# A mixture of experts on one core: the experts' second matrices loaded from another queue, without pacing

## The chip, the cores and the metric

One core of a Trainium2 chip runs the whole program. The metric is the device time in microseconds of one execution; the time of the kernel before is the median of three runs, 293.93 us (292.63 to 295.63). All data are fp32.

## The reference

A small language tower over 16 sequences of 128 tokens with 192 features: an embedding with layer norm, a causal linear attention with 12 heads, and a soft mixture of 64 experts. Only the last of these is touched by the change. Its core is:

```
xs = jnp.einsum('bmd,bmnp->bnpd', xn, d)          # dispatch: one slot per expert and sequence
h  = gelu(jnp.einsum('bnpd,ndh->bnph', xs, w1) + b1)   # w1: 64 x 192 x 768
ys = jnp.einsum('bnph,nhd->bnpd', h, w2) + b2          # w2: 64 x 768 x 192
y  = jnp.einsum('bnpd,bmnp->bmd', ys, c)          # combine, added to h
```

Each expert sees 16 rows only (one slot for each sequence), so the work is mostly the reading of w1 and w2: 64 experts with 576 KB of each, 75.5 MB in all.

## The kernel before

**Tiling.** The experts are taken in pairs (32 pairs), four pairs make a group, and there are eight groups, g = 0 to 7. In SBUF stands a ring of eight slots; a slot holds one pair's w1 (1152 KB, in each partition one unbroken run of 9216 bytes) and one pair's w2 (1152 KB, in each partition two runs of 4608 bytes, one for each expert). Even groups use slots 0 to 3, odd groups slots 4 to 7, so two groups of w1 and two groups of w2 fit at a time. In this text w1(g) and w2(g) are the four pairs of group g.

**Loads before the experts.** During the embedding and the attention SP issues the eight pairs of groups 0 and 1, and pair 8 (the first of group 2) into spare room, from which VectorE copies it into slot 0 (L1215, L1233). So of group 2 three pairs remain to be loaded, of groups 3 to 7 four each.

**The expert loop on TensorE** (L793 to L851) runs in this order for a group: w1 products (48 matmuls, wait for `w1_loaded` of all four slots, and count `w1_used` at their end), the permutation of the group before, six transposes of h, the combine of the group before (32 matmuls in two halves, with waits for VectorE's additions), the b2 product, and the w2 products (24 steps of one bank, L838 to L850, wait for `w2_loaded` of all four slots, count `w2_used`). Group 2 has two combines, and the last group has another order: permutation and combine of group 6 stand ahead of its w1 products, and its w2 products come in two halves (t = 0 to 2 and 3 to 5), each with a wait for its own half of w2 (L842 to L844).

**ScalarE** (L1422 to L1443) does for a group: wait for `w1_used`, copy half of h (L1426), keep y of the group before (L1420), the Gelu in two parts (L1432), wait for `w2_used`, copy y (L1443). Its next wait is for `w1_used` of the next group.

**Order of the loads.** SP is one queue and issues, for g = 2 to 7: wait `w1_used` of g-2 (L379), w1(g) slot by slot, where the fourth slot's load is issued only when the first one's has landed (L382); wait `w2_used` of g-2 (L386); w2(g) slot by slot, where each waits until the w1 of the same slot has landed (L389). For g = 7 each w2 slot comes in two halves of 576 KB (runs of 2304 bytes), all first halves and then all second halves, the second ones paced by the landing of the first (L397). All of this makes the order of arrival w1(2), w2(2), w1(3), w2(3), ..., w1(7), w2(7), with three to four loads in flight. After them SP waits for the results and stores them (L402 to L411).

Of the kernel before, what the change touches and what calls it, by code (L numbers as in the profile page):

```python
# [21 lines left out]
NG = NE // G  # L22
GP = G // 2
KT1 = 2 * D // P
KT2 = F // P
SLOTS = 2 * GP
# [17 lines left out]
def tower_kernel(nc, x, types, tok_table, pos_table, type_table, gamma, beta, wq, wk, wv, wo, phi, scale,  # L44
                 w1, b1, w2, b2, out):
    with ExitStack() as ctx:
# [3 lines left out]
        def sem(name):  # L50
            return ctx.enter_context(nc.semaphore(name))
# [45 lines left out]
        def w1_slot(k):  # L97
            return ring[:, k * SLOT:k * SLOT + W1C].rearrange("p (k f) -> p k f", k=KT1)

        def w2_slot(k):  # L100
            return ring[:, k * SLOT + W1C:(k + 1) * SLOT].rearrange("p (e t d) -> p e t d", e=2, t=KT2)
# [129 lines left out]
        w1_loaded = [sem(f"w1_loaded{k}") for k in range(SLOTS)]  # L231
        w2_loaded = [[sem(f"w2_loaded{half}_{k}") for k in range(SLOTS)] for half in range(2)]
        w1_used = sem("w1_used")
        w2_used = sem("w2_used")
# [24 lines left out]
        def landed(k):  # L259

            return 16 * J * ((k - FIRST) // NB + 1)
# [42 lines left out]
        def couple(n):  # L304
            return n % 4 // 2 * 4 + n // 4 * 2 + n % 2
# [11 lines left out]
        def load_projection(queue, n, w):  # L317
            load_rows(queue, lambda j: w_a[:, j, n * D:(n + 1) * D], lambda q: w_b[q, n * D:(n + 1) * D], w, wqkv_loaded)

        block = ctx.enter_context(nc.Block())  # L320

        @block.sync
        def _(sp):
            raw = ids.bitcast(I32)
            sp.dma_start(raw[0:B, 0:S], x).then_inc(ids_loaded, 16)
            sp.dma_start(raw[0:B, S:2 * S], types).then_inc(ids_loaded, 16)
            sp.dma_start(pos_sb, pos_table).then_inc(tables_loaded, 16)
            sp.dma_start(type_sb, type_table.rearrange("(o t) d -> o t d", o=1).to_broadcast([P, 2, D]))\
                .then_inc(tables_loaded, 16)
            sp.dma_start(gam, gamma.rearrange("(o d) -> o d", o=1).to_broadcast([P, D])).then_inc(norm_loaded, 16)  # L330
            sp.dma_start(bet, beta.rearrange("(o d) -> o d", o=1).to_broadcast([P, D])).then_inc(norm_loaded, 16)
            sp.wait_ge(pt_summed, 1)
            sp.dma_start(pos_type.rearrange("(p t) d -> p t d", t=2), pt_sb).then_inc(pt_stored, 16)


            sp.wait_ge(tok_landed[0][J - 1], 16)
            load_projection(sp, 0, wq)
            load_projection(sp, 1, wk)


            w1_pairs = w1.rearrange("(n e) k f -> n (e k) f", e=2).rearrange("n (p k) f -> n p k f", k=KT1)
            w2_pairs = w2.rearrange("(n e) (p t) d -> n p e t d", e=2, t=KT2)

            def load_w1(slot, pair):
                sp.dma_start(w1_slot(slot), w1_pairs[pair]).then_inc(w1_loaded[slot], 16)

            def load_w2(slot, pair):
                sp.dma_start(w2_slot(slot), w2_pairs[pair]).then_inc(w2_loaded[0][slot], 16)  # L348

            def load_w2_half(slot, pair, half):  # L350
                t = slice(half * (KT2 // 2), (half + 1) * (KT2 // 2))
                sp.dma_start(w2_slot(slot)[:, :, t, :], w2_pairs[pair][:, :, t, :]).then_inc(w2_loaded[half][slot], 16)

            for slot in range(EARLY_SLOT):

                k = NB - 1 + slot
                if slot == 0:
                    sp.wait_ge(tok_landed[k][J - 1], 16)
                elif k < NC:
                    sp.wait_ge(emb_landed[k % NB], landed(k))  # L360
                load_w1(slot, slot)
                load_w2(slot, slot)


            sp.wait_ge(pv_full, J * NC)
            load_w1(6, 6)
            load_w2(6, 6)
            load_w1(7, 7)
            sp.dma_start(ahead_w1, w1_pairs[SLOTS]).then_inc(ahead_w1_loaded, 16)
            sp.wait_ge(yt_full, J * NC)  # L370
            load_w2(7, 7)

            sp.wait_ge(xs_full, NC)
            sp.dma_start(ahead_w2, w2_pairs[SLOTS]).then_inc(ahead_w2_loaded, 16)

            for g in range(2, NG):
                i, u = g // 2, g % 2
                own = range(GP * u, GP * (u + 1))
                sp.wait_ge(w1_used, g - 1)  # L379
                for slot in own:  # L380
                    if slot >= GP * u + 3:
                        sp.wait_ge(w1_loaded[slot - 3], 16 * (i + 1))  # L382
                    if g == 2 and slot == 0:
                        continue
                    load_w1(slot, i * SLOTS + slot)
                sp.wait_ge(w2_used, g - 1)  # L386
                if g < NG - 1:
                    for slot in own:
                        sp.wait_ge(w1_loaded[slot], 16 * (i + 1))  # L389
                        if g == 2 and slot == 0:  # L390
                            continue
                        load_w2(slot, i * SLOTS + slot)
                else:
                    for half in range(2):
                        for slot in own:
                            if half:
                                sp.wait_ge(w2_loaded[0][slot], 16 * (i + 1))  # L397
                            else:
                                sp.wait_ge(w1_loaded[slot], 16 * (i + 1))
                            load_w2_half(slot, i * SLOTS + slot, half)  # L400

            for half in range(2):  # L402
                for scalar in (True, False):
                    c = couple(4 * half + (0 if scalar else 2))
                    if scalar:
                        sp.wait_ge(finished, 2 * (half + 1))
                    else:
                        sp.wait_ge(added, (NG - 1) * NC + 2 * (half + 1))
                    sp.dma_start(out[J * c:J * (c + 2)].rearrange("b m d -> m b d"), hidden[:, J * c:J * (c + 2), :])\
                        .then_inc(out_stored, 16)  # L410
            sp.wait_ge(out_stored, 16 * 4)  # L411
# [843 lines left out]
        def _(act):  # L1255
# [159 lines left out]
            def keep_y(g):  # L1415
                if g == 0:

                    act.wait_ge(w2_loaded[0][0], 32)
                act.wait_ge(permuted, g + 1)
                act.copy(y_sb[g % 2], psum[:, 4, 0:D]).then_inc(y_ready, 1)  # L1420

            for g in range(NG):  # L1422
                if g == NG - 1:
                    keep_y(g - 1)
                act.wait_ge(w1_used, g + 1)
                act.copy(h_sb[:, :, 0:P // 2].rearrange("p t c -> p c t"),  # L1426
                         psum[:, 0, 0:F // 2].rearrange("p (c t) -> p c t", t=KT2)).then_inc(h_copied, 1)
                if 0 < g < NG - 1:
                    keep_y(g - 1)
                for part, (t0, t1) in enumerate(((0, 4), (4, KT2))):  # L1430
                    act.wait_ge(bias_added, 2 * g + (part + 1))
                    act.activation(act_t[:, t0:t1, :], h_t[:, t0:t1].rearrange("p t e b -> p t (e b)"), ACT.Gelu)\  # L1432
                        .then_inc(act_ready, 1)
                if g == SOFT:
                    act.wait_ge(log_c_ready, 1)
                    act.activation(logit, logit, ACT.Exp).then_inc(exp_c_ready, 1)
                if g == SOFT + 1:
                    for n in range(2):
                        act.wait_ge(combine_turned, n + 1)
                        act.copy(weight_rows[:, 4 * n:4 * (n + 1), :],  # L1440
                                 psum[:, 5 + n, :].rearrange("p (g m) -> p g m", m=S)).then_inc(rows_kept, 1)
                act.wait_ge(w2_used, g + 1)
                act.copy(y_in, psum[:, 4, 0:2 * D]).then_inc(y_taken, 1)  # L1443
            keep_y(NG - 1)
            for n in range(NC):
                if at_end(n, True):
# [30 lines left out]
```

## Time and profile before

| | |
|---|---|
| median of three runs | 293.93 us |
| profiled execution | 294.04 us |
| its span | 292.3 us |
| TensorE matmul busy | 238.9 us (82%) |
| VectorE busy | 166.6 us (57%) |
| ScalarE busy | 102.9 us (35%) |
| GpSimd busy | 62.3 us (21%) |
| moved by DMA | 82.30 MB |
| share of DMA in the chain that ended last | 45% |
| mean granted clock of TensorE | 0.94 |

The table is read from the page of the profiled execution. The share of busy time is a mean over stages; the strip of 40 slices (7.3 us each) tells them apart. The embedding and the attention take the first 139 us; the loads of the first groups come beside them. From 88 to 124 us the DMA engines rest, from 131 to 278 us they are at 8 or 9 tenths. The queue of SP is "q1", that of ScalarE "q10".

### The profile page before, as it was taken

How to read it: one execution, taken by the hardware profiler on the slowest of the kernel's cores; microseconds unless marked ns; L12 is line 12 of the kernel's file. 1: busy time of each engine (PE TensorE's matmuls, PEld its weight loads, DVE VectorE, ACT ScalarE, POOL GpSimd, SP SyncE). 2: the span in 40 equal slices, each digit the busy share in tenths (PEclk: the TensorE clock that was granted, in tenths of full speed). 3: DMA queues.
4: the chain of work that ended last, by engine and by line, in shares of the span. 5: the costliest groups of instructions: out<-in, count | busy, mean ns of one | idle time of the engine just before them, and what ended most of it. 6: DMA issues, size and time to landing. Idle time of an engine off the chain costs nothing.

```text
span 292.3 us, 6720 instructions
## 1 busy us (share of the span) xinstructions
PE 238.9 (82%) x2769; PEld 151.4 (52%) x2769; DVE 166.6 (57%) x495; ACT 102.9 (35%) x255; POOL 62.3 (21%) x78
## 2 busy tenths in 40 slices
PE   2968799999999999987899949698876566779990
PEld 2947476667777788554345434344433422433450
DVE  6885758797888977864546543535351700625302
ACT  1013636767675786724314340020301100210211
POOL 4738685759325000000200000000000000000000
PEclk9997689999999999999999975989999977999997
DMA  4569277657690000079899999999999999999906
GB/s 83 173 151 333 59 245 231 272 137 257 218 422 23 3 3 2 2 288 423 302 414 389 426 417 412 421 420 408 423 418 412 417 424 411 414 424 386 352 29 215
DMA packets 22079, 82.30 MB, mean 282 GB/s; under 512 B 2560, under 2 KB 8416, under 8 KB 17952
## 3 DMA queue, kind: packets, MB, share of 16 engines
q1 hardware_dynamic: 18192, 78.37, 68.2%
q0 software_dynamic: 2208, 2.56, 4.4%
q10 hardware_dynamic: 1648, 0.94, 1.2%
q8 instruction: 22, 0.36, 0.5%
q14 instruction: 9, 0.07, 0.1%
HBM read 80.09 MB, written 1.77 MB: 280 GB/s over the span
## 4 chain that ended last, share of the span: by engine, by line
DMA 45%; PE 27%; DVE 17%; ACT 5%; issue 3%; SPq 1%; DVEq 0%; ACTq 0%
DMA ring<-in_L_ffn_w_dram 44%; PE psum L493 22%; PE psum L272 5%; DVE ring L883 4%; DVE late L888 3%; ACT ring L1309 2%; DVE late L915 1%; DVE hidden L893 1%; ACT late L1318 1%; ACT ring L1296 1%; SPq L348 1%; DMA ring<-in_mask_BS_i_dram 1%; ACT combine_t L1328 1%; DVE late L961 1%; DVE late L1003 0%
## 5 line engine op out<-in xcount | busy, mean ns | idle before, releaser
L493 PE MATMUL psum<-ring 128*32 128x128 f32 (+5 forms) x908 | 65.1, 327 | 6.7 <-ACT ring L1309 2.4
L493 PE MATMUL psum<-late 128*32 128x32 f32 (+4 forms) x800 | 57.0, 290 | 15.3 <-DVE hidden L1185 10.2
L493 PEld LDWEIGHTS psum<-late 128*32 128x32 f32 (+3 forms) x800 | 40.9, 167 | 32.9 <-DVE hidden L1185 13.0
L493 PEld LDWEIGHTS psum<-ring 128*32 128x32 f32 (+3 forms) x908 | 44.7, 150 | 21.7 <-issue 8.0
L493 PE MATMUL psum<-ring,late 128*32 128x384 f32 (+2 forms) x428 | 46.5, 511 | 3.8 <-DMA ring<-in_L_ffn_w_dram 2.6
L1185 DVE TENSOR_TENSOR hidden<-hidden,psum 128x384 f32<-128x384 f32 x60 | 29.2, 549 | 27.7 <-PE psum L493 27.3
L493 PE MATMUL psum<-ring,group_slots 128*32 128x384 f32 x384 | 35.8, 525 | 8.8 <-DMA ring<-in_L_ffn_w_dram 8.1
L883 DVE SCALAR_TENSOR_TENSOR ring<-ring,late 128x512 f32<-128x512 f32 x48 | 31.1, 689 | 8.7 <-ACT ring L1309 7.7
L493 PEld LDWEIGHTS psum<-ring,late 128*32 128x32 f32 (+1 forms) x428 | 21.5, 128 | 23.7 <-issue 23.5
L1204 DVE COPY late<-psum 128x384 f32<-128x384 f32 x8 | 7.9, 983 | 45.3 <-PE psum L493 45.3
L487 POOL COPY group_slots<-slots_t 64x192 f32<-64x192 f32 (+1 forms) x16 | 5.6, 348 | 126.1 <-PE psum L493 81.3
L1309 ACT ACTIVATE ring<-psum 128x512 f32<-128x512 f32 x48 | 26.1, 595 | 9.7 <-PE psum L493 9.7
L493 PEld LDWEIGHTS psum<-ring,group_slots 128*32 128x32 f32 x384 | 13.9, 117 | 29.4 <-issue 28.1
L1426 ACT COPY late<-psum 128x384 f32<-128x384 f32 x8 | 7.9, 990 | 48.8 <-PE psum L493 48.8
L1443 ACT COPY late<-psum 128x384 f32<-128x384 f32 x8 | 3.8, 479 | 55.8 <-PE psum L493 55.8
L272 PE MATMUL psum<-ident,late 128*128 128x128 f32 x112 | 18.6, 283 | 4.4 <-ACT late L1426 1.3
L440 POOL DMA_INDIRECT late<-pos_type_table,late x10 | 17.4, 1735 | 8.8 <-DMA late<-in_L_tok_tok_table_dram,late 7.1
L432 POOL DMA_INDIRECT late<-in_L_tok_tok_table_dram,late x16 | 16.5, 1034 | 7.6 <-issue 4.6
L272 PEld LDWEIGHTS psum<-ident,late 128*128 128x128 f32 x112 | 12.7, 141 | 10.5 <-ACT late L1426 3.0
L272 PE MATMUL psum<-ident,ring 128*128 128x128 f32 (+2 forms) x81 | 12.3, 280 | 5.2 <-DVE ring L1033 3.4
L272 PEld LDWEIGHTS psum<-ident,ring 128*128 128x128 f32 (+2 forms) x81 | 9.7, 150 | 8.8 <-POOL ring L425 3.4
L450 POOL TENSOR_SCALAR hidden<-late 128x192 f32<-128x192 f32 x12 | 8.7, 729 | 19.9 <-DVE late L937 19.8
(121 smaller groups left out, 223.5 us busy)
## 6 DMA issues: line engine op xcount, KB each, us to landing
ring<-in_L_ffn_w_dram SPq DMA_DIRECT2D x58, 1152.0 KB, 11.1
ring<-in_L_ffn_w_dram SPq DMA_DIRECT2D x8, 576.0 KB, 6.1
late<-in_L_ffn_w_dram SPq DMA_DIRECT2D x2, 1152.0 KB, 10.2
out_dram<-hidden SPq DMA_DIRECT2D x4, 384.0 KB, 3.8
late<-in_L_tok_tok_table_dram,late POOLq DMA_INDIRECT x16, 4.5
ring<-in_L_tok_type_table_dram SPq DMA_DIRECT2D x1, 192.0 KB, 3.1
pos_type_table<-ring SPq DMA_DIRECT2D x1, 192.0 KB, 1.9
ring<-in_L_attn_Wq_dram SPq DMA_DIRECT2D x2, 96.0 KB
```

Source lines behind the costliest of these rows:

```text
L272: return pe.transpose(to, of, ident[0:rows, 0:rows])
L432: pool.indirect_dma_start(out=emb[:, k % NB, j, :], out_offset=None, in_=tok_table, in_offset=bass.IndirectOffsetOnAxis(ap=idx[:, 0, k * J ...
L440: pool.indirect_dma_start(out=emb[:, k % NB, j, :], out_offset=None, in_=pos_type, in_offset=bass.IndirectOffsetOnAxis(ap=idx[:, 1, k * J ...
L450: ins = pool.tensor_scalar(rows[:, j, :], emb[:, k % NB, j, :], rs[:, EMB + j:EMB + j + 1], neg_mean[:, j:j + 1], ALU.mult, ALU.add)
L487: pool.tensor_copy(group_slots[q, u, :, :, B * e:B * e + J * done], slots_t[q, :, pairs, 0:J * done])\
L493: return pe.matmul(to, of, by, start=start, stop=stop, skip_group_check=True)
L883: dve.scalar_tensor_tensor(out=p, in0=p, scalar=1.0, in1=mask.unsqueeze(1).to_broadcast([P, 4, S]), op0=ALU.add, op1=ALU.mult).then_inc(ma ...
L888: tick(dve.bn_stats(stats[:, at + j, :], rows(j)))
L1185: dve.tensor_tensor(rows, rows, psum[:, sum_bank(g, n), 0:J * D].rearrange("p (j d) -> p j d", j=J), ALU.add).then_inc(added, 1)
L1204: dve.tensor_copy(h_sb[:, :, P // 2:P].rearrange("p t c -> p c t"), psum[:, 1, 0:F // 2].rearrange("p (c t) -> p c t", t=KT2)).then_inc(h_ ...
L1309: act.activation(p, psum[:, 2 * part:2 * part + 2, 0:2 * S], ACT.Square, bias=1.0, scale=0.25)\
L1426: act.copy(h_sb[:, :, 0:P // 2].rearrange("p t c -> p c t"), psum[:, 0, 0:F // 2].rearrange("p (c t) -> p c t", t=KT2)).then_inc(h_copied, 1)
```

## The change

The w2 loads of groups 2 to 7 leave SP's queue. ScalarE issues those of group g + 2 right after its copy of y of group g, which follows its wait for `w2_used` of g. The guards that remain are the ones that make the slot free: `w1_used` on SP, `w2_used` on ScalarE. What goes: SP's wait for `w2_used`, the wait of each w2 load for the w1 of its slot, and the pacing of the second halves of group 7. The pacing among w1 loads (L382) stays. Same bytes, same sizes of loads, same halves for group 7.

```
-                sp.wait_ge(w2_used, g - 1)
-                if g < NG - 1:
-                    for slot in own:
-                        sp.wait_ge(w1_loaded[slot], 16 * (i + 1))
-                        if g == 2 and slot == 0:
-                            continue
-                        load_w2(slot, i * SLOTS + slot)
-                else:
-                    for half in range(2):
-                        for slot in own:
-                            if half:
-                                sp.wait_ge(w2_loaded[0][slot], 16 * (i + 1))
-                            else:
-                                sp.wait_ge(w1_loaded[slot], 16 * (i + 1))
-                            load_w2_half(slot, i * SLOTS + slot, half)
```
```
+            def refill_w2(g):
+
+                parts = ((0, KT2),) if g < NG - 1 else ((0, KT2 // 2), (KT2 // 2, KT2))
+                for half, (t0, t1) in enumerate(parts):
+                    for slot in range(GP * (g % 2), GP * (g % 2 + 1)):
+                        if g == 2 and slot == 0:
+                            continue
+                        act.dma_start(w2_slot(slot)[:, :, t0:t1, :], w2_pairs[g // 2 * SLOTS + slot][:, :, t0:t1, :])\
+                            .then_inc(w2_loaded[half][slot], 16)
...
                 act.wait_ge(w2_used, g + 1)
                 act.copy(y_in, psum[:, 4, 0:2 * D]).then_inc(y_taken, 1)
+                if g + 2 < NG:
+                    refill_w2(g + 2)
```

## Rows read from the trace of the kernel before

**Rows 1.** The page: the strip of 40 slices, DMA share and rate.
```profile
DMA  4569277657690000079899999999999999999906
GB/s 83 173 151 333 59 245 231 272 137 257 218 422 23 3 3 2 2 288 423 302 414 389 426 417 412 421 420 408 423 418 412 417 424 411 414 424 386 352 29 215
```

**Rows 2.** The chain that ended last, in time: start us, us, what.
```profile
244.30 14.90 DMA ring<-in_L_ffn_w_dram
...
259.22 8.41 DMA ring<-in_L_ffn_w_dram
...
267.64 5.74 DMA ring<-in_L_ffn_w_dram
...
273.40 6.06 DMA ring<-in_L_ffn_w_dram
```

**Rows 3.** Windows: us, busy of each engine, PEclk, DMA share, GB/s.
```profile
145.00:146.00 1.00, 0.82 (x7) 0.58 (x7) 0.40 (x1) 0.00 (x0) 0.00 (x0) 1.00 0.43 138
154.00:155.00 1.00, 1.00 (x17) 0.21 (x8) 0.00 (x0) 0.00 (x0) 0.00 (x0) 1.00 0.93 316
221.50:236.00 14.50, 11.33 (x117) 6.16 (x121) 6.63 (x13) 2.10 (x4) 0.69 (x2) 0.91 1.02 417
267.60:273.40 5.80, 5.80 (x54) 2.28 (x53) 1.55 (x3) 0.99 (x1) 0.00 (x0) 1.00 0.98 347
```

**Rows 4.** Timeline of TensorE, groups 0, 4 to 7: start us, us, what, [idle before].
```profile
147.10 4.08 PE L493 MATMUL psum<-ring,late 128*32 128x384 f32 x48 [0.23 <-ACT late L1432]
...
204.20 4.05 PE L493 MATMUL psum<-ring,group_slots 128*32 128x384 f32 x48
214.40 4.08 PE L493 MATMUL psum<-ring,late 128*32 128x384 f32 x48
221.45 4.08 PE L493 MATMUL psum<-ring,group_slots 128*32 128x384 f32 x48 [2.97 <-DMA ring<-in_L_ffn_w_dram]
233.06 5.77 PE L493 MATMUL psum<-ring,late 128*32 128x384 f32 x48 [1.29 <-DMA ring<-in_L_ffn_w_dram]
244.01 5.56 PE L493 MATMUL psum<-ring,group_slots 128*32 128x384 f32 x48 [5.18 <-DMA ring<-in_L_ffn_w_dram]
256.67 4.08 PE L493 MATMUL psum<-ring,late 128*32 128x384 f32 x48 [0.88 <-DMA ring<-in_L_ffn_w_dram]
268.01 4.08 PE L493 MATMUL psum<-ring,group_slots 128*32 128x384 f32 x48
275.55 2.14 PE L493 MATMUL psum<-ring,late 128*32 128x384 f32 x24 [0.47 <-ACT late L1432]
279.60 2.14 PE L493 MATMUL psum<-ring,late 128*32 128x384 f32 x24 [0.42 <-DMA ring<-in_L_ffn_w_dram]
```

**Rows 5.** Timeline of SP's queue: start us, us, what.
```profile
126.29 0.72 SPq L369 DMA_DIRECT2D late<-in_L_ffn_w_dram  x1
127.05 0.48 SPq L348 DMA_DIRECT2D ring<-in_L_ffn_w_dram  x1
139.25 0.38 SPq L374 DMA_DIRECT2D late<-in_L_ffn_w_dram  x1
235.95 8.31 SPq L348 DMA_DIRECT2D ring<-in_L_ffn_w_dram  x4
244.30 15.25 SPq L345 DMA_DIRECT2D ring<-in_L_ffn_w_dram  x4
```

**Rows 6.** Timeline of ScalarE and its queue, same columns.
```profile
139.27 0.48 ACTq L1413 DMA_DIRECT2D late<-in_L_ffn_b_dram  x1
238.88 0.48 ACT L1443 COPY late<-psum 128x384 f32<-128x384 f32 x1 [9.89 <-PE psum L493]
249.63 0.99 ACT L1426 COPY late<-psum 128x384 f32<-128x384 f32 x1 [10.26 <-PE psum L493]
```

**Rows 7.** DMA issues of the page: size and median us from issue to landing.
```profile
ring<-in_L_ffn_w_dram SPq DMA_DIRECT2D x58, 1152.0 KB, 11.1
```

**Rows 8.** DMA issues from 138 to 160 us, same columns.
```profile
late<-in_L_ffn_w_dram SPq DMA_DIRECT2D x1, 1152.0 KB, 6.8
late<-in_L_ffn_b_dram ACTq DMA_DIRECT2D x1, 48.0 KB, 6.7
```

More of the change, by code:

```diff
@@ L320, in tower_kernel @@
         block = ctx.enter_context(nc.Block())
+        w2_pairs = w2.rearrange("(n e) (p t) d -> n p e t d", e=2, t=KT2)
         @block.sync
@@ L341, in _ @@
             w1_pairs = w1.rearrange("(n e) k f -> n (e k) f", e=2).rearrange("n (p k) f -> n p k f", k=KT1)
-            w2_pairs = w2.rearrange("(n e) (p t) d -> n p e t d", e=2, t=KT2)
             def load_w1(slot, pair):
@@ L348, in load_w2 @@
                 sp.dma_start(w2_slot(slot), w2_pairs[pair]).then_inc(w2_loaded[0][slot], 16)
-            def load_w2_half(slot, pair, half):
-                t = slice(half * (KT2 // 2), (half + 1) * (KT2 // 2))
-                sp.dma_start(w2_slot(slot)[:, :, t, :], w2_pairs[pair][:, :, t, :]).then_inc(w2_loaded[half][slot], 16)
             for slot in range(EARLY_SLOT):
```

## The prediction

> **What bounds the kernel now.** I read the strip of slices first. From 131 us to 263 us the DMA engines stand at 8 or 9 tenths and move 389 to 426 GB/s, but for one slice at 302; before that they rest for some 35 us, since all slots are full [rows 1]. The windows give the level of the stage, 417 GB/s, and its only real holes: one at 144 to 146 us (138 GB/s), a shallow one around 154 us (316), and the last stretch, where the loads are halves, at 347 [rows 3]. The chain of waits then says that nothing but loads stands between 244.30 and 279.46 us [rows 2]. The timeline of TensorE shows the same from the other side: it waits for loads ahead of w1(5), w2(5), w1(6), w2(6) and the last half of w2(7) [rows 4]. The period of a group is 244.01 - 221.45 = 22.6 us, so four pairs of one matrix take 11.3 us. TensorE's own work for a group, from the start of its w1 products to the end of its w2 products, is 214.40 + 4.08 - 204.20 = 14.3 us [rows 4]. The stage is bound by the DMA, and the change leaves its bytes as they are.
>
> There is a second thing in these rows, and it decides. At the end the loads and TensorE are tied. The last half lands at 279.46 [rows 2]; TensorE starts w2(6) at 256.67, w1(7) at 268.01, the first half of w2(7) at 275.55 and could start the second at 279.18; it waited 0.42 us [rows 4]. So from the start of w2(6) there is a chain of 22.9 us (279.60 - 256.67) to the start of the last 24 matmuls, and it is hidden only since w2(6) lands a whole group's traffic, 22.8 us, ahead of the last byte. What follows the last half (12.7 us of the span) is the same in both kernels.
>
> **The change, part by part.**
>
> *SP's waits go.* SP holds w1(3) no longer behind w2(2), and w2 loads no longer wait for a landing. What can come back is holes in the DMA stage. The one at 144 to 146 us stays: there w1(2) has just been freed, and w2(2) isn't free before 147.10 + 4.08 = 151.2 us [rows 4]. The dip near 154 us and its neighbours are worth about 0.7 us, and the halves at 347 against 417 GB/s over 5.8 us hold 1.0 us, of which the short runs keep a part. I take -1.2 us for the end of the loads; bounds 0 and -2.0.
>
> *ScalarE's issues.* Twenty-seven loads, eight of them halves issued in a row: 3 + 4 x 4 + 8. One issue took 0.48 us on ScalarE's queue [rows 6], so four take 1.9 us and the eight 3.8 us. They stand behind the copy of y and ahead of the copy of h of the next group. For group 5 the copy ends at 239.36, the issues would end at 243.2, and the copy of h was at 249.63 [rows 6]. Even where w1(6) is already there, TensorE needs 4 us for w1(6) after the w2 products of 4 us, so h comes 8 us after the start of w2(5) and ScalarE is free 8.4 us after it: 0.4 us late, in front of a wait for w2(6). Cover: that wait. Cost 0; upper bound 0.5 us each for six groups if the wait were gone, 3 us, lower bound 0.
>
> *Whether ScalarE is held at an issue.* Five loads were issued within 2.6 us and none was held; the last two took 0.72 and 0.48 us [rows 5]. In steady work about four are in flight (11.1 us to land, 2.8 us each) [rows 7]. The change puts four on up to four, and at group 7 eight on up to four. No row shows twelve in flight. Lower bound 0; upper bound: ScalarE is held until no more than five are left, so until w2(6) and three halves have landed (3 x 1.5 = 4.4 us), and the copy of h for group 6 comes only then, with 6.2 us from there to w2(6) (w1 to w2 is 10.2 us less 4 for w1) [rows 4]: 10.6 us. I take 0, as the nearest row is the five free ones.
>
> *The order of arrival.* This is the term that matters. Before, w2(6) was followed by w1(7) and w2(7). Now w1(7) is issued once w1(5) is used, w2(6) once w2(4) is used, on two queues that share the same DMA engines. How they share is shown by no row of weights. The nearest: 48 KB of b2 went out on ScalarE's queue at 139.27, 0.02 us after 1152 KB on SP's [rows 5, 6], and landed after 6.7 us, the large load after 6.8 [rows 8]. That excludes neither equal bytes, nor equal turns, nor service in the order of issue. I let the share run from 1:1 to 3:1 for w1 (its runs are 9216 bytes, those of w2 4608, so turns by run would be 2:1) and walk through the loads in units of 11.3 us for four pairs. With 2:1, w1(3) and w1(4) land near 174 and 191 us, w2(3) only near 202. From then TensorE meets every w1 in time and waits for every w2: w2(4) near 231 where it was wanted at 214, w2(5) near 245, w2(6) near 265, while w1(7) has landed near 258. The DMA never rests meanwhile: when SP's queue is empty, w2 has all of it, so the last byte comes at the same time. With 1.3:1 and with 3:1 the walk ends in the same place; with w2 favoured w1(7) is the last to land and the end is later still or equal. In all of these, when w2(6) lands only w2(7) is left, 11.8 us of traffic (279.46 - 267.64) [rows 2]. TensorE then needs its 22.9 us. So the last 24 matmuls start 22.9 - 11.8 - 0.1 = 11.0 us after the last byte instead of 0.1 us: **+11.0 us**.
>
> The Trainium skill (DMA: Bandwidth & Descriptors, Issuing engines are not separate DMA queues) says that loads issued by different engines run on the same 16 DMA engines and interleave, so a second queue saves issue time only. By that the walk holds, and the expected gain of a second queue is none. In the same page (Queues, rings and completion order) the engine takes turns between queues at the boundary of packets; no row here shows how large these are.
>
> *The clock.* TensorE waits longer and in one piece. After 5.18 us of idleness the 48 matmuls of w1(6) took 5.56 us, after 0.88 us those of w2(6) 4.08 [rows 4]. In the new order TensorE has 6 us of idleness or more ahead of w2(6), on the chain: +1.6 us. Bounds 0 and 3.2 (w1(7) as well).
>
> *Sum.* +11.0 + 1.6 - 1.2 = +11.4 us on the profiled execution's 294.04, which stands 0.1 us above the median of 293.93: 305.4, rounded to **305 us**.
>
> **Rivals.**
>
> *The queues stay in step* (297 to 300). If both queues get equal bytes, w2(g) and w1(g+1) can each move at half rate, shifted by half a period, and land nearly when they do now. In the walk with 1:1 w1(7) is half done when w2(6) lands: 11.8 + 5.7 us of traffic remain, the chain sticks out by 5.4 us, less 1.2: 298 us. For it: equal loads in size and number. Against: it needs the shares equal within a tenth; at 1.1:1 the walk is already at the end of the forecast. Chance 0.14.
>
> *ScalarE is held at its issues* (308 to 316). Price above, 10.6 us at most on top of the 305, halved if only the four of a group are too many; it decides once more than five to eight loads in flight are refused. Chance 0.14.
>
> *Not slower: the tie holds* (291.5 to 295). w2(6) would have to land no later than 22.9 us ahead of the last byte, as now. The mechanism: the DMA engines serve the two queues largely in the order of issue, and w2(6), free since w2(4) was used at 218 us, is issued ahead of w1(7), free at 225 us in the old timing (221.45 + 4) [rows 4]. Then w1(7) doesn't overtake, the holes of 1.2 us close, and the time is 293.9 - 1.2 = 292.7. It decides if a later issue doesn't take bandwidth from an earlier one of the other queue. For it: b2 landed together with the large load issued just ahead of it, after 6.7 us for its 48 KB [rows 8], and no row has two long streams. Against: those two were issued 0.02 us apart, so the row tells nothing of a load issued microseconds later, and the loads stand on two queues, each served by the engines on its own account. Chance 0.12; its 1.2 us are less than 1%, so 0.08 goes to the same and 0.04 to faster, for halves that run better than I take them.
>
> The forecast keeps 0.60.
>
> **How the numbers follow.** 1% of this kernel is 2.9 us, about what a measurement tells from no change. The forecast's own spread is the clock term and the holes: 302 to 308. For 8 in 10 the range takes in the case in step (298) and the lower half of the held ScalarE (310): 297.5 to 310.5. Slower by over 1%: 0.60 + 0.14 + 0.14 = 0.88, less 0.02 for an in-step case that comes out milder: 0.86. Same 0.08 + 0.01, faster 0.04 + 0.01, the last hundredths from the case in step.
>
> **What would show it.** In the timeline of TensorE the waits for loads move from w1 to w2: idle times of 6 to 15 us ahead of w2(4), w2(5), w2(6), and none ahead of w1(5), w1(6), w1(7). The last landing stays at 277 to 280 us, while the second half of w2(7) starts some 11 us after it, released by ScalarE's or VectorE's work rather than by a load. The DMA strip shows no more zeros than before in the stage, and falls to zero earlier against the end. On ScalarE's queue 27 issues of about 0.5 us; one of several microseconds would be the held ScalarE. Wrong would be: w2(6) started before 260 us (in step or in order of issue), or DMA slices below 9 between 160 and 270 us, which would mean full slots and a starved queue that I excluded.

## The result and the profile after

The changed kernel takes 317.2 us (median of four runs, 314.28 to 317.71) where the kernel before takes 294.3 us on the same chip: a ratio of 1.076 (95% interval 1.071 to 1.082), 22.9 us slower. Where single runs of a kernel fell more than 1.5% above its fastest, as four of e6's six did below, ratios are taken from the others alone. The direction was as forecast. The size was not: 305 us was forecast, and 317.2 lies above the range of 297.5 to 310.5.

The profiled run took 316.76 us with a span of 315.0. First the page's strip of 40 slices (7.9 us each):

```profile
DMA  4668388375910001999999999999999999910006
GB/s 86 171 183 290 61 317 323 56 301 153 419 59 3 3 2 23 406 387 338 389 425 419 421 415 412 423 414 424 414 412 412 423 413 403 389 54 3 0 0 202
```

Against [rows 1] the stage of loads looks untouched: 9 tenths throughout, 387 to 425 GB/s but for one slice of 338. What is new are the slices of 54, 3, 0 and 0 GB/s ahead of the last one: the loads have ended at 279.9 us, and it takes TensorE 22 us more to reach its last 24 expert matmuls. The timeline of TensorE shows where it fell behind (start us, us, what, [idle before]):

```profile
209.04 0.92 PE L475 MATMUL psum<-late 128*128 128x192 f32 x4
222.39 1.54 PE L272 MATMUL psum<-ident,late 128*128 128x128 f32 x6 [12.43 <-ACT late L1418]
232.72 5.90 PE L475 MATMUL psum<-ring,late 128*32 128x384 f32 x48 [2.35 <-DMA ring<-in_L_ffn_w_dram]
248.64 4.08 PE L475 MATMUL psum<-ring,late 128*32 128x384 f32 x48
256.52 0.92 PE L475 MATMUL psum<-late 128*128 128x192 f32 x4
270.35 1.54 PE L272 MATMUL psum<-ident,late 128*128 128x128 f32 x6 [12.92 <-ACT late L1418]
278.27 5.32 PE L475 MATMUL psum<-ring,late 128*32 128x384 f32 x48
290.88 4.08 PE L475 MATMUL psum<-ring,group_slots 128*32 128x384 f32 x48
301.97 2.14 PE L475 MATMUL psum<-ring,late 128*32 128x384 f32 x24
```

Line 475 is L493 of [rows 4]. The matmuls on the second halves of w2(7) start at 301.97 instead of 279.60, 22.4 us later, and w2(6) (the 48 matmuls at 278.27) starts 21.6 us later than its 256.67 there. The two idle times of 12 us end with L1418, ScalarE's copy of h. So TensorE did not wait for w2(6) alone; it waited for ScalarE. ScalarE's own timeline, same columns:

```profile
183.99 9.18 ACTq L1411 DMA_DIRECT2D ring<-in_L_ffn_w_dram  x4
...
205.30 16.19 ACTq L1411 DMA_DIRECT2D ring<-in_L_ffn_w_dram  x4
221.53 0.81 ACT L1418 COPY late<-psum 128x384 f32<-128x384 f32 x1 [15.75 <-issue]
238.70 1.94 ACTq L1411 DMA_DIRECT2D ring<-in_L_ffn_w_dram  x4
252.79 16.66 ACTq L1411 DMA_DIRECT2D ring<-in_L_ffn_w_dram  x8
269.49 0.81 ACT L1418 COPY late<-psum 128x384 f32<-128x384 f32 x1 [16.23 <-issue]
```

The four issues of w2(6) took 1.94 us, 0.48 us each as in [rows 6]; by the landing times only two earlier loads were still in flight on ScalarE's queue then. The four of w2(4) took 9.18 us, those of w2(5) 16.19 us and the eight of w2(7) 16.66. The chain of waits takes the latter apart:

```profile
253.20 0.49 ACTq L1411
...
253.72 0.49 ACTq L1411
...
254.24 7.69 ACTq L1411
...
261.96 2.61 ACTq L1411
...
264.60 1.48 ACTq L1411
...
266.11 0.53 ACTq L1411
...
266.67 2.79 ACTq L1411
...
269.49 0.81 ACT late L1418
```

With three loads of w2(6) and three halves of w2(7) in flight, the next issue isn't taken for 7.69 us, and ScalarE stands still at it. Its copy of h is queued behind.

The landings come from the view of one line in a stretch that holds one issue. The last load of w2(6), issued at 240.15:

```profile
L1411 ACTq DMA_DIRECT2D ring<-in_L_ffn_w_dram x1: 491/491/491, 240.1 to 240.1; - x1
...
DMA to landing us min/median/max: 27.9/27.9/27.9
```

and the last half of w2(7), issued at 266.67:

```profile
L1411 ACTq DMA_DIRECT2D ring<-in_L_ffn_w_dram x1: 2787/2787/2787, 266.7 to 266.7; - x1
...
DMA to landing us min/median/max: 13.2/13.2/13.2
```

So w2(6) landed at 268.05 and the last byte at 279.9, 11.8 us later, where the sum had 11.8; the last byte came at 279.46 before [rows 2]. The 22.4 us divide as follows:

- w2(6) lands at 268.05, 11.4 us after the 256.67 at which it started before: 11.0 for the order of arrival, 0.4 since the last byte is later by as much.
- From that landing to the start of w2(6) at 278.27: 10.2 us. Of these ScalarE is held for 1.4 more, and the path from its copy of h through transposes, Gelu and combine takes 8.8 (269.49 to 278.27); warm and without the hold it takes 6.2 and lies beside the load.
- From w2(6) to the last 24 matmuls 23.7 us instead of 22.9: the 48 matmuls of w2(6) took 5.32 us at the lower clock instead of 4.08, and the wait of 0.42 us for the last half is gone, which leaves 0.8.

What follows took 13.0 us instead of 12.7. That makes up the 22.7 us between the two profiled runs.

### The profile page after: what moved, and what is told of

It reads as the page before. It is cut to its first block, busy times and chain, and to the rows that moved or that the text cites. A ratio compares the mean times of both kernels' runs of the same rounds, so it can differ in the third digit from the quotient of the medians.

```text
span 315.0 us, 6714 instructions
## 1 busy us (share of the span) xinstructions
PE 242.5 (77%) x2769; PEld 153.8 (49%) x2769; DVE 166.9 (53%) x495; ACT 102.4 (33%) x255; POOL 62.7 (20%) x78
## 3 DMA queue, kind: packets, MB, share of 16 engines
q10 hardware_dynamic: 8992, 28.07, 22.7%
## 4 chain that ended last, share of the span: by engine, by line
PE 40%; DMA 26%; DVE 16%; ACT 6%; ACTq 6%; issue 3%; DVEq 0%; SPq 0%
PE psum L475 35%; DMA ring<-in_L_ffn_w_dram 23%; ACTq L1411 6%; PE psum L272 5%; DVE ring L865 4%; DVE late L870 3%; DMA late<-in_L_ffn_b_dram 2%; ACT ring L1291 2%; DVE hidden L1167 1%; DVE late L897 1%; DVE hidden L875 1%; DMA ring<-in_mask_BS_i_dram 1%; ACT late L1300 1%; ACT ring L1278 1%; ACT late L1435 1%
## 5 line engine op out<-in xcount | busy, mean ns | idle before, releaser
L475 PE MATMUL psum<-late 128*32 128x32 f32 (+4 forms) x800 | 61.2, 308 | 15.5 <-DVE hidden L1167 10.2
L475 PE MATMUL psum<-ring 128*32 128x128 f32 (+5 forms) x908 | 64.1, 325 | 7.1 <-ACT ring L1291 2.4
L475 PEld LDWEIGHTS psum<-late 128*32 128x32 f32 (+3 forms) x800 | 43.8, 177 | 34.3 <-DVE hidden L1167 13.4
L475 PEld LDWEIGHTS psum<-ring 128*32 128x32 f32 (+3 forms) x908 | 43.6, 149 | 22.0 <-issue 7.5
L475 PE MATMUL psum<-ring,late 128*32 128x384 f32 (+2 forms) x428 | 47.9, 526 | 4.9 <-DMA ring<-in_L_ffn_w_dram 3.9
L272 PE MATMUL psum<-ident,late 128*128 128x128 f32 x112 | 19.9, 299 | 29.2 <-ACT late L1418 25.6
L475 PE MATMUL psum<-ring,group_slots 128*32 128x384 f32 x384 | 34.3, 507 | 0.7 <-DVE hidden L1167 0.7
L475 PEld LDWEIGHTS psum<-ring,late 128*32 128x32 f32 (+1 forms) x428 | 21.6, 131 | 26.6 <-issue 26.4
L272 PEld LDWEIGHTS psum<-ident,late 128*128 128x128 f32 x112 | 13.7, 149 | 35.2 <-ACT late L1418 26.8
L1418 ACT COPY late<-psum 128x384 f32<-128x384 f32 x8 | 7.6, 946 | 64.0 <-PE psum L475 32.0
L1190 DVE TENSOR_TENSOR late<-psum,b_t 128x512 f32<-128x512 f32 (+1 forms) x16 | 8.2, 554 | 32.6 <-PE psum L272 32.6
```

Source lines behind the costliest of these rows:

```text
L272: return pe.transpose(to, of, ident[0:rows, 0:rows])
L475: return pe.matmul(to, of, by, start=start, stop=stop, skip_group_check=True)
L1190: dve.tensor_tensor(h_t[:, t0:t1], psum[:, 2 + part, 0:(t1 - t0) * P].rearrange("p (t e b) -> p t e b", e=G, b=B), b1_t[:, t0:t1, g * G:(g ...
L1418: act.copy(h_sb[:, :, 0:P // 2].rearrange("p t c -> p c t"), psum[:, 0, 0:F // 2].rearrange("p (c t) -> p c t", t=KT2)).then_inc(h_copied, 1)
```

## The experiments

Theory A: two causes that add, the place of w2(6) before the last byte (about 10.5 us) and ScalarE held at full queue (about 12 us). Its rivals were one cause alone, or a cost of two concurrent streams as such. The medians below stand against the kernel before on the same chip, which had 294.9 us for e1 to e4, 295.5 for e5 to e7 and 295.4 for e8 to e10.

### e1: the issues where ScalarE has nothing behind them

```
                         .then_inc(act_ready, 1)
+                if 3 <= g < NG - 1:
+                    refill_w2(g + 1)
...
                 act.copy(y_in, psum[:, 4, 0:2 * D]).then_inc(y_taken, 1)
-                if g + 2 < NG:
+                if g < 2:
                     refill_w2(g + 2)
```

> The changed kernel, but ScalarE issues the w2 loads of groups 4 to 7 behind the Gelu of the group before (for group g + 1 behind the Gelu of g), where its next work waits for w2 anyway, instead of ahead of the next copy of h. Groups 2 and 3 as in the changed kernel. Theory A (two causes: ScalarE held at full queue costs about 12 us, the order of arrival about 10.5): TensorE has no wait of 12 us for the copy of h, w2(6) starts right after its landing near 266 us, and the time is 303 to 306 us. Theory B (only the order of arrival and the cold clock cost; the hold is beside a wait for loads anyway): 315 to 318 us, unchanged. Theory C (only the hold costs): 292 to 296 us.

Measured: 307.5 us, ratio 1.038 (1.028 to 1.048). TensorE's timeline in the profiled run (309.12 us, above the median):

```profile
233.58 5.80 PE L475 MATMUL psum<-ring,late 128*32 128x384 f32 x48 [17.48 <-DMA ring<-in_L_ffn_w_dram]
...
258.48 0.87 PE L272 MATMUL psum<-ident,late 128*128 128x128 f32 x6 [0.25 <-DVE late L1186]
269.68 6.52 PE L475 MATMUL psum<-ring,late 128*32 128x384 f32 x48 [6.08 <-DMA ring<-in_L_ffn_w_dram]
294.57 2.14 PE L475 MATMUL psum<-ring,late 128*32 128x384 f32 x24
```

The transposes no longer wait, and w2(6) starts on its load. The hold costs 317.2 - 307.5 = 9.7 us, or 10.3 when each kernel is set against the kernel before measured with it. The rest is 1.5 us above the upper end of theory A's 303 to 306: w2(6) started at 269.68, not near 266, and the path behind it took 24.9 us instead of 22.9 at the lower clock. Theories B and C fall.

### e7: only the last refill moved

```
                         .then_inc(act_ready, 1)
+                if g == NG - 2:
+                    refill_w2(g + 1)
...
-                if g + 2 < NG:
+                if g + 2 < NG - 1:
                     refill_w2(g + 2)
```

> The changed kernel with only the issue of w2(7) moved behind the Gelu of group 6; w2(4), w2(5), w2(6) are issued where the changed kernel issues them, so ScalarE is still held for about 16 us at w2(5). Theory A (the hold at w2(5) lies beside a wait for w2(4), which lands near 232 us anyway; only the hold at w2(7) is on the path): 305 to 309 us, the time of e1. Rival (both holds cost, about 5 us each): 311 to 314 us.

Measured: 306.28 us, as e1. TensorE's timeline:

```profile
233.27 5.84 PE L475 MATMUL psum<-ring,late 128*32 128x384 f32 x48 [3.29 <-DMA ring<-in_L_ffn_w_dram]
```

ScalarE is still held at w2(5) here: its four issues run from 207.75 to 221.09, 13.3 us. It costs nothing, as TensorE waits 3.29 us more for w2(4) after the late copy of h and what follows from it (2.35 us in the changed kernel, above). A stall of 13 us is free at one place, and one of 16.7 us at the other is on the path.

### e5: the hold without a second queue

```
                 act.wait_ge(w1_used, g + 1)
+                if g == 6:
+                    for slot in range(GP):
+                        act.wait_ge(w2_loaded[0][slot], 16 * 4)
                 act.copy(h_sb[:, :, 0:P // 2].rearrange("p t c -> p c t"),
```

> The kernel before (one queue, old order, all pacing) with one wait added: ScalarE copies its half of h of group 6 only when the four w2 loads of group 6 have landed, as the hold makes it do in the changed kernel, but without a second queue or another order. Theory A (the hold costs because the copy of h, the transposes, the Gelu and the combine then come after the landing and no longer beside it): w2(6) landed near 256.6 us and starts 6.2 us (warm clock) to 8.8 us (cold, as in the changed kernel from 269.49 to 278.27) later, 262.8 to 265.4; 300 to 303 us. Rival (the hold is harmless in itself, its cost in the changed kernel is something else of two queues): 293 to 296 us.

Measured: 303.72 us, ratio 1.027 (1.018 to 1.036), 8.2 us slower and 0.7 us above the expectation. The interval is clear of 1, though its lower end lies under 2%. ScalarE and then TensorE:

```profile
256.76 0.80 ACT L1429 COPY late<-psum 128x384 f32<-128x384 f32 x1 [18.89 <-DMA ring<-in_L_ffn_w_dram]
```
```profile
257.62 1.54 PE L272 MATMUL psum<-ident,late 128*128 128x128 f32 x6 [5.92 <-ACT late L1429]
265.53 6.31 PE L493 MATMUL psum<-ring,late 128*32 128x384 f32 x48
```

From copy to w2(6) 8.77 us, the 8.78 of the changed kernel. The six transposes take 1.54 us here and there, 0.87 in e1, where TensorE had not idled. A held ScalarE turns work that lay beside the load into work behind it.

### e9: the order alone, on one queue

```
+                if g == NG - 2:
+                    sp.wait_ge(w1_used, g)
+                    for slot in range(GP, SLOTS):
+                        if slot >= GP + 3:
+                            sp.wait_ge(w1_loaded[slot - 3], 16 * (i + 1))
+                        load_w1(slot, i * SLOTS + slot)
                 sp.wait_ge(w2_used, g - 1)
```

> The kernel before, all on SP's queue with its pacing, but w1(7) is issued ahead of w2(6) instead of behind it; nothing else differs, there is no second queue, no sharing and no hold. Theory A (w2(6) 11.8 instead of 22.8 us ahead of the last byte leaves a chain of 22.9 us uncovered by 11.0 us, and a cold clock adds 1 to 3 us): last landing at 279 to 280 us, w2(6) starts near 267.6, 305.5 to 308 us. Rival (the order at the end is covered by something, the loss of e1 comes from the middle of the stage): 293 to 298 us.

Measured: 306.49 us, ratio 1.041 (1.034 to 1.049), +11.1 us. TensorE's timeline:

```profile
242.53 6.53 PE L501 MATMUL psum<-ring,group_slots 128*32 128x384 f32 x48 [6.58 <-DMA ring<-in_L_ffn_w_dram]
265.40 5.34 PE L501 MATMUL psum<-ring,late 128*32 128x384 f32 x48 [10.13 <-DMA ring<-in_L_ffn_w_dram]
278.01 4.08 PE L501 MATMUL psum<-ring,group_slots 128*32 128x384 f32 x48
289.11 2.14 PE L501 MATMUL psum<-ring,late 128*32 128x384 f32 x24
```

The loop's own loads of w1(7) are left out in turn. No second queue, no hold, not a byte more, and four loads that change places cost 11 us. The profiled run was the fastest of the four (303.58 us). By its landing times the last byte came at 277.0, sooner than the expected 279 to 280, and 11.6 us after the start of w2(6), which was at 265.40 and not near 267.6: both came early, and the distance was as expected. TensorE waits 10.13 us for w2(6) and then has 23.7 us to go (289.11 - 265.40).

### e10: both, on one queue

The edits of e9 and e5 together.

> e9_order_on_one_queue and the wait of e5_h_waits_for_w2 together: one queue, w1(7) ahead of w2(6), and ScalarE copies h of group 6 only when w2(6) has landed. Theory A (these two are the whole of the change's cost): order 11.0, copy of h to w2(6) at a cold clock 8.8, cold matmuls about 2, so w2(6) starts near 276.5 and the time is 314 to 318 us, the time of the changed kernel. Rival (a part of the cost needs two queues): under 312 us.

Measured: 316.52 us (316.25 to 316.93), ratio 1.074 (1.068 to 1.079), against 317.2 and 1.076 of the changed kernel.

```profile
269.16 0.81 ACT L1437 COPY late<-psum 128x384 f32<-128x384 f32 x1 [30.07 <-DMA ring<-in_L_ffn_w_dram]
```
```profile
277.93 5.71 PE L501 MATMUL psum<-ring,late 128*32 128x384 f32 x48
302.03 2.14 PE L501 MATMUL psum<-ring,late 128*32 128x384 f32 x24
```

The kernel before with these two edits has the changed kernel's times to within 0.4 us at both places (278.27 and 301.97). The start of w2(6) was expected near 276.5 and came 1.4 us later; the time met its range. That closes the account: nothing of size is left for two streams as such.

### e3: w1 in short runs too

```
-                    load_w1(slot, i * SLOTS + slot)
+                    for n in range(2):
+                        c = slice(n * (W1C // 2), (n + 1) * (W1C // 2))
+                        sp.dma_start(ring[:, slot * SLOT + c.start:slot * SLOT + c.stop],
+                                     w1_pairs[i * SLOTS + slot].rearrange("p k f -> p (k f)")[:, c])\
+                            .then_inc((w1_loaded, w1b_loaded)[n][slot], 16)
```

> As e1_issue_after_gelu, but each w1 load of groups 2 to 7 comes as two loads of 576 KB with runs of 4608 bytes in each partition, like w2's. Theory 'turns by run' (the engines alternate between the queues run by run, so 9216 against 4608 bytes gave w1 two thirds): now the two streams share equally, a w1 pair takes some 5.6 us instead of 4.2 while both run, w2(4) lands some 5 to 15 us earlier than in e1, w2(6) near 257 to 262 us, and the time is 297 to 302 us. Theory 'w1 is favoured for another reason' (SP's queue served first, or fewer loads in flight): w2 pairs still take 8 us while w1 runs, and the time is that of e1.

Measured: 306.3 us, as e1, so the expected time missed; the mechanism did not. The view of DMA queues in 8 us of the changed kernel in which both queues had work (213.5 to 221.5), and in 7 us of e3 (212 to 219): packets, MB, share.

```profile
q1 hardware_dynamic: 266, 2.16, 64.9%
q10 hardware_dynamic: 272, 1.18, 36.1%
```
```profile
q10 hardware_dynamic: 340, 1.49, 52.8%
q1 hardware_dynamic: 337, 1.39, 49.2%
```

Equal counts in both, so the queues share by the run and not by the byte: with 9216 against 4608 bytes SP's queue gets two thirds, with equal runs half. The counts include some packets of a few bytes, 48 and 52 in the two stretches; worked out from the MB, the runs of weights are 234 and 256 in the first, so bytes stand at 1.83:1 and not quite 2:1. TensorE's timeline in e3:

```profile
222.24 6.39 PE L480 MATMUL psum<-ring,late 128*32 128x384 f32 x48 [10.39 <-DMA ring<-in_L_ffn_w_dram]
...
267.03 6.19 PE L480 MATMUL psum<-ring,late 128*32 128x384 f32 x48 [6.83 <-DMA ring<-in_L_ffn_w_dram]
```

w2(4) started at 222.24 instead of e1's 233.58. At the end it hardly matters, as all of w1(7) but its last half load has landed when w2(6) does: w2(6) started at 267.03 against 269.68. The prediction's case of queues in step (1:1) needed this split and would have given 298 us; with this split, and w2 issued at e1's places, the time is 306.3. In the walk w1(7) was half done when w2(6) landed; in the trace it was nearly all in.

### e2, e6 and e8: holding w1 back

All three build on e1 (e8 on e7) and let SP wait for w2: e2 for the matching slot of the group before, e6 for all four slots of it, e8 for the third load of w2(6) and ahead of w1(7) only.

```
e2  +   if g > 2:        sp.wait_ge(w2_loaded[0][(slot + GP) % SLOTS], ...)
e6  +   if g > 2:        for slot in own: sp.wait_ge(w2_loaded[0][(slot + GP) % SLOTS], ...)
e8  +   if g == NG - 1:  sp.wait_ge(w2_loaded[0][2], 16 * 4)
```

e2's line stands ahead of each single load of w1, those of e6 and e8 ahead of the four.

> As e1_issue_after_gelu, and SP issues each w1 load of groups 3 to 7 only when the w2 of the matching slot of the group before has landed, so w1(7) can't arrive ahead of w2(6). Theory A: w2(6) lands about 22 us ahead of the last byte again, near 257 us; but w1(7) shares the engines with w2(7) and lands some 14 us after w2(6), near 271, so its products start 3 to 5 us later than in the kernel before: 297 to 301 us, 4 to 7 us under e1. A theory in which two concurrent streams cost by themselves (worse rate), and not by their order: the same time as e1 within 1.5 us.

> As e1_issue_after_gelu, and SP issues w1(g) for g = 3 to 7 only when all four w2 loads of group g-1 have landed (e2_order_kept let the first w1 load go when the first w2 load had landed, so w1(7) still ran beside w2(6)). Theory A (the position of w2(6) against the last byte is the whole remaining cost): w2(6) lands 17 us or more ahead of the last byte and not 11.9; w1(7) shares with w2(7) and its products start some 3 to 6 us later than before: 297 to 302 us, with a small gap of the DMA engines after w2 lands. Rival (the remaining 12 us of e1 come from two concurrent streams as such or from the cold clock): 305 us or more.

> As e7_last_refill_moved, with one gate only: SP issues w1(7) when the third load of w2(6) has landed, so w2(6) has the engines for itself and w1(7) follows (e6_gate_by_group gated every group and left the queues empty three times, which made it no test of the order). w2(6) should land near 255 us, 24 us ahead of the last byte, without a hole. TensorE is still late from the earlier groups: w1(6) starts near 252.5, w2(6) near 262.7, w1(7) near 274, the last 24 matmuls near 285.6. Theory A (place of w2(6) against the last byte): 299 to 302 us, 5 to 7 us under e7. Rival (two concurrent streams cost as such): the time of e7, 305 to 308 us.

e2: 305.51 us where 297 to 301 was expected.

```profile
264.98 6.24 PE L477 MATMUL psum<-ring,late 128*32 128x384 f32 x48 [4.38 <-DMA ring<-in_L_ffn_w_dram]
```

w2(6) started 4.7 us ahead of e1's profiled run, where the expected landing near 257 would have made it some 12: a gate by the slot lets w1(7) go once a quarter of w2(6) is in, and then w1 takes the larger share. The gate did in part what it was to do, and the time followed in part. e6: 315.33 us (310.11 to 318.91), ratio 1.051 (1.041 to 1.062), slower than e1 where 297 to 302 was expected. The strip of its profiled run (315.19 us) is read for the holes alone:

```profile
DMA  4578388476900001999979997996996999999006
GB/s 78 174 194 288 69 308 303 95 291 190 421 20 3 3 2 34 419 391 347 379 266 405 422 368 278 419 414 237 425 422 242 414 411 370 403 422 373 4 2 201
```

The slices of 266, 278, 237 and 242 GB/s are the holes: with w1 gated and w2 issued only behind the Gelu, both queues ran empty there. So e6 is no test of the order. e8 is a cleaner one: 303.43 us against e7's 306.28, with w2(6) no longer waiting for a load at all:

```profile
262.42 4.08 PE L477 MATMUL psum<-ring,late 128*32 128x384 f32 x48
285.95 2.14 PE L477 MATMUL psum<-ring,late 128*32 128x384 f32 x24
```

The profiled run met the expected 262.7 and 285.6 closely, but it was the fastest of four (300.5 us); by the medians the gate gives 2.9 us where 5 to 7 were expected, and by the ratios (1.031 against 1.037, with intervals that overlap) 1.7, so the gain isn't clear of the noise. Its direction is that of theory A; the proof of the order is e9. In e8 w2(6) still starts 5.8 us later than before (262.42 against 256.67), on no load: TensorE is late from the groups before, in which w1 overtook w2 as well. And ScalarE is held once more, at w2(7):

```profile
259.54 8.06 ACTq L1413 DMA_DIRECT2D ring<-in_L_ffn_w_dram  x7
```

Its copy of y comes only after that, and TensorE waits 1.67 us for it behind w2(6), where it waited 0.6 in the changed kernel.

### e4: the pacing alone

```
                     for slot in own:
-                        sp.wait_ge(w1_loaded[slot], 16 * (i + 1))
...
-                            if half:
-                                sp.wait_ge(w2_loaded[0][slot], 16 * (i + 1))
-                            else:
-                                sp.wait_ge(w1_loaded[slot], 16 * (i + 1))
                             load_w2_half(slot, i * SLOTS + slot, half)
```

> The kernel before with one part of the change alone: all loads stay on SP's queue in the same order, but w2 loads don't wait for any landing (SP still waits for w1_used and w2_used). SP may be held at a full queue, and nothing but loads stands behind it. Theory A (the order of arrival and the held ScalarE are the costs, pacing in itself is not): 292 to 294.5 us, the same as before or up to 1.5 us faster, since the small holes of the DMA engines near 154 us and in the halves close. Rival (more loads in flight lower the rate): DMA slices below 410 GB/s in the stage and 297 us or more.

Measured: 294.21 us, ratio 1.001 (0.996 to 1.006): no difference. SP is held too, in its timeline:

```profile
258.53 9.19 SPq L352 DMA_DIRECT2D ring<-in_L_ffn_w_dram  x8
```

Eight issues in 9.19 us, with nothing behind them but loads. So leaving out the pacing cost nothing here, where one queue keeps the order and the engine that is held has no other work.

## Why the prediction was wrong

**What bounds the kernel: right.** The loads and TensorE were tied at the end, and e9 and e5 each break one side of the tie and lose its full price.

**The order of arrival, +11.0 us: right, to 0.1 us.** w2(6) landed 11.8 us ahead of the last byte, and the landings of the walk for w2 were near: w2(4) at 232.5 (231 forecast), w2(6) at 268 (265). w1(7) was not: it landed at 265.4 where 258 was forecast, only 2.7 us ahead of w2(6). The term needs w1(7) to be in by then, and it held with less to spare than the walk gave it. The share of 2:1 by runs, which no row of before could show, is measured by the packet counts, at 1.83:1 in bytes.

**ScalarE held at an issue, taken as 0: this is the step that failed.** It cost 9.7 us by e1 and 10.2 us in the trace. The upper bound of 10.6 us had the right path (the copy of h comes only after, then the chain to w2(6)), but its closeness is luck, as both of its parts were off and cancel: ScalarE was held 1.4 us beyond the landing of w2(6) and not 4.4, and the chain from the copy of h took 8.8 us and not 6.2. The rival's range of 308 to 316 was within 1.2 us of the result. The choice between the bounds was wrong. I took the five loads of [rows 5] as the nearest row; but three of those five were w1 loads, with half the runs of a w2 load, while the change puts up to twelve loads of w2 into one queue. The row was the nearest and still far: a count of five that pass says nothing of twelve, and 14 in 100 was too little for a case that the rows did not exclude. The range left it half out.

**The issues at 0.48 us each: right where only two loads were in flight on the queue** (1.94 us for four), wrong elsewhere, as above.

**The signs to look for.** An issue of several microseconds was named as the sign of the held ScalarE, and it is what the trace shows. The last byte at 279.9 and the start of w2(6) after 260 were met too. The idle times of 6 to 15 us ahead of w2(4), w2(5) and w2(6) were not: TensorE waited 2.35 us for w2(4) and for neither of the others, and its two long idle times, 12.43 and 12.92 us, stand ahead of the transposes and end with ScalarE's copy of h. The last 24 matmuls started 22 us after the last byte where some 11 were forecast.

**The holes of the DMA, -1.2 us: wrong.** The last byte came at 279.9, 0.4 us later than before. e4, at a ratio of 1.001, shows no gain from leaving out the pacing.

**The clock, +1.6 us: right in kind.** The 48 matmuls of w2(6) took 1.2 us more, which left 0.8 us behind w2(6) in the changed kernel and 2.0 in e1; another 2.6 us of it (8.8 against 6.2) are in the hold's term.

**The rule of the Trainium skill** (DMA: Bandwidth & Descriptors, Issuing engines are not separate DMA queues) held for the rate: with two queues it was 417 GB/s in the window below, as with one [rows 3]. By that rule a second queue saves issue time and nothing else. Here it saved nothing that counted, and the issues took 16.7 us on an engine with work of its own. The window of the changed kernel (us, busy of each engine, PEclk, DMA share, GB/s):

```profile
213.50:221.50 8.00, 0.00 (x0) 0.00 (x0) 0.00 (x0) 0.00 (x0) 0.00 (x0) 0.50 1.01 417
```

The other section of that page of the Trainium skill (Queues, rings and completion order) has each engine take turns between queues packet by packet. The equal counts of 266 and 272 agree with it if a turn holds as many runs of one queue as of the other; how many runs make a turn isn't shown.

## What to carry to other kernels

Ahead of moving transfers to a compute engine's queue, count how many can be in flight there, and ask what stands behind the issue: a full queue stopped the engine here, and the stall cost what the next instruction released, not its own length. In a stage bound by transfers the order decides how much work is left when the last byte lands; an order of issue on one queue is a schedule, and two queues give it up. A wait that looks like pacing may cost nothing to keep.

## What the runs showed of the hardware

- By the issue and landing times of the changed kernel, ScalarE's issues with up to four of its loads in flight took at most 0.5 us each. Of those with five to eight in flight, each load in 256 runs, some passed as fast and others were held, four of them for 7.5 to 7.7 us. Halves of 576 KB, also in 256 runs, counted much like whole loads: the hold of 7.69 us in the chain above came with three of each. In e3 SP's queue took ten loads of 576 KB in 128 runs before it was held. That points to a limit in runs and not in bytes; it wasn't tried by itself.
- Two queues with work got equal numbers of packets from the DMA engines (266 to 272, 337 to 340), so the queue with the longer runs got more bytes: 2.16 against 1.18 MB at 9216 against 4608 bytes.
- From 213.5 to 221.5 us, where TensorE had done nothing since 210, its granted clock was 0.50, the lower of its two levels (1.2 GHz), and the six transposes that followed took 1.54 us instead of 0.87.
